# Front stage of a GNN kernel: edge MLP in groups of eight columns, the GCN projection ahead of the edge counts, and the counts unrolled with four row sets

**Profile.** How to read it: one execution, slowest core, us unless ns; L and a number is a source line. 1 busy time by engine, 2 the same in 40 slices (tenths; PEclk the granted TensorE clock), 3 DMA queues, 4 the chain that set the end, 5 groups by cost and what they waited for, 6 DMA issues and landing times. The chain is left out here.

```text
span 1622.7 us, 20423 instructions
## 1 busy us (share of the span) xinstructions
PE 1452.7 (90%) x5580; PEld 801.8 (49%) x5581; DVE 1047.0 (65%) x2123; ACT 528.5 (33%) x1407; POOL 847.8 (52%) x1008
## 2 busy tenths in 40 slices
PE   5987555897999999999899899899999969999995
PEld 3875222475666666667444344344444434444441
DVE  6875976554889889887754212389833428995341
ACT  4443000335777777775300111263100025410000
POOL 3777730125777777773025000255577725557774
PEclk9998999998999999999999999999999999999999
DMA  7000040004445445444450000047987732696776
GB/s 261 28 30 29 20 28 0 17 20 117 125 120 129 120 124 126 118 126 154 168 202 1 1 0 0 0 156 271 323 268 210 210 98 103 245 324 175 210 208 185
DMA packets 139286, 204.85 MB, mean 126 GB/s; under 512 B 72544, under 2 KB 74080, under 8 KB 139232
## 3 DMA queue, kind: packets, MB, share of 16 engines
q0 software_dynamic: 40832, 124.59, 26.3%
q1 hardware_dynamic: 98016, 79.52, 15.6%
q10 hardware_dynamic: 384, 0.07, 0.0%
HBM read 147.30 MB, written 56.83 MB: 126 GB/s over the span
## 5 line engine op out<-in xcount | busy, mean ns | idle before, releaser
L1475 DVE SCALAR_TENSOR_TENSOR counts_by_dst<-ps,comp,counts_by_dst 128x512 f32<-128x512 f32 x336 | 222.3, 743 | 32.3 <-ACT counts_by_src L1520 30.7
L1560 PE MATMUL ps<-basis,h_cols 128*128 128x512 f32 x512 | 223.0, 598 | 1.5 <-PEq L1155 1.5
L1054 ACT ACTIVATE hot_y<-hot,slot 128x128 f32<-128x128 f32 x608 | 184.9, 388 | 0.1
L951 POOL DMA_INDIRECT h_cols<-up_table,nodes x152 | 147.4, 970 | 44.0 <-issue 23.1
L1116 PEld LDWEIGHTS ps<-hot_y,msg 128*128 128x128 f32 x1216 | 159.7, 197 | 21.5 <-issue 1.4
L1116 PE MATMUL ps<-hot_y,msg 128*128 128x128 f32 x1216 | 162.3, 277 | 0.0
L1560 PEld LDWEIGHTS ps<-basis,h_cols 128*128 128x128 f32 x512 | 98.2, 192 | 124.5 <-issue 121.1
L661 POOL TENSOR_TENSOR rstd<-rstd,minus_half 128x1 f32<-128x1 f32 x32 | 17.4, 543 | 269.0 <-DVE rstd L652 269.0
L325 POOL DMA_INDIRECT edge_slots<-counts_by_dst,pos_i x112 | 117.1, 1045 | 55.1 <-issue 32.8
L1118 PE MATMUL ps<-hot_y,msg 128*128 128x384 f32 x304 | 124.1, 490 | 0.0
L1002 DVE TENSOR_TENSOR counts_by_dst<-counts_by_dst,ps 128x1024 f32 x77 | 93.9, 1220 | 41.4 <-PE ps L1118 40.9
(11 more groups left out here) (287 smaller groups left out, 2537.3 us busy)
## 6 DMA issues: line engine op xcount, KB each, us to landing
rel_table<-counts_by_dst SPq DMA_DIRECT2D x16, 1024.0 KB, 6.0
rel_table<-counts_by_dst SPq DMA_DIRECT2D x8, 1280.0 KB, 6.5
rel_table<-counts_by_src SPq DMA_DIRECT2D x4, 2048.0 KB
basis<-in_L_gnn_basis SPq DMA_DIRECT2D x8, 1024.0 KB, 10.2
rel_table<-counts_by_dst SPq DMA_DIRECT2D x8, 768.0 KB, 3.5
edge_slots<-zeros SPq DMA_DIRECT2D x10, 512.0 KB, 6.8
hidden<-edge_slots SPq DMA_DIRECT2D x76, 64.0 KB, 2.6
weights<-in_L_gnn_W SPq DMA_DIRECT2D x4, 1024.0 KB, 13.5
```

Source lines behind the costliest of these rows:

```text
L951: pool.indirect_dma_start(out=G[:, r, q, :], out_offset=None, in_=v.up_table, in_offset=bass.IndirectOffsetOnAxis(ap=nodes[r][:, q:q + 1], ...
L1054: last = act.activation(hot_y[b][:, q, m, :], hot[r][:, q, :], ACT.Copy, scale=slot[r][:, q, 4 + m:5 + m])
L1475: dve.scalar_tensor_tensor(row, ps[:, 4 * (t % 2) + b, :], comp[:, layer, k:k + 1], row, ALU.mult, ALU.add).then_inc(dve_mix, 1)
L1560: last = pe.matmul(ps[:, 4 * (t % 2) + b, :], hT[:, k, t * P:(t + 1) * P], basis[:, b, k, :], start=(k == 0), stop=(k == KT - 1))
```

**Starting point.**

| what | value |
|---|---|
| median of three runs (lowest, highest) | 1625.0 us (1623.22, 1630.14) |
| the profiled execution: time, span | 1624.37 us, 1622.7 us |
| busy share of the span: PE, DVE, ACT, POOL | 90%, 65%, 33%, 52% |
| PE busy, 20-us stretches from 20 to 140 us | 19.55, 16.08, 20.00, 16.96, 16.39, 15.27 us |
| scatters (L325), first and last start | 29.2, 221.6 us |
| count matmuls (L601), first and last start | 154.6, 287.4 us |
| DVE busy from 180 to 200 us (first counting pass) | 20.00 us of 20 |
| DVE busy from 240 to 260 us (second counting pass) | 12.74 us of 20 |
| one 128x1024 copy of the counts on ACT (L783) | 1.03 us |
| ACT busy from 160 to 220 us | 0.00 us |
| granted clock 40 to 60 and 140 to 160 us, else from 60 to 220 us | 0.83, 0.74, 1.00 |

**Computes.**

```python
edge_index = jnp.stack([src, dst])
h = jnp.maximum(_layernorm(x, axis=-1), 0.0)
x = x + _L0_gnn_ref(h, edge_index, L0_gnn_weight, L0_gnn_bias)   # GCN: normalised adjacency @ (h @ weight) + bias
...
# of the second layer (edge_feats is edge_attr_8, 17408 x 8; hidden width 64)
h = edge_feats
for W in (W_mlp1, W_mlp2, W_mlp3):
    h = SILU_2MOM * jax.nn.silu(h @ W / jnp.sqrt(jnp.float32(W.shape[0])))
```

**Change tried.** The edge MLP takes eight columns to a group (activations 512 wide in place of 256), and its buffers lie in rooms that are free at that time. Routing starts in the second round of the MLP in place of the fifth; VectorE builds the tile one-hots of eight columns in one instruction, and twelve lane one-hots may be ahead. The normalisation and its transposes move from the last eight rounds of the MLP to behind it, and the GCN projection moves there from the GCN block. The counting loops are unrolled; four source row sets rotate in place of two; registers with the bin numbers are loaded twenty at a time; ScalarE builds the target rows of two of three groups of eight tiles, as relu(1 - |target - place|). The second pass starts its row sets before the first pass is copied out. The rows for the scatter lie in the upper half of each count row, so that only the copy of the second pass waits for the scatters.

```diff
-    G = 4
-    ITERS = COLS // (2 * G)
+    G = 8
+    SETS_OF_COLS = COLS // G
+    ITERS = -(-SETS_OF_COLS // 2)
     GROUPS = 2 * BINS
-    INNER = 28 * G
+    FIT = N // 2 // ROW
+    INNER = FIT * BINS
+    assert COLS % G == 0 and INNER % G == 0
     HALF = N // 2
+    assert G // 2 * P == v.D
     SET = 4
     SETS = TILES // SET
-    STEPS = SETS // 2
-    CODES = 4
-    ROOT_AT = 4
-    NORM_AT = 9
+    HOT_RING = 4
+    OCT = 8
+    LANES = 12
+    OCTS = TILES // OCT
+    REGS = 20
+    assert TILES % OCT == 0 and PAIRS % 4 == 0
+    ROOT_AT = 3
...
+        h1, h2, h3 = ([v.h[:, 2 * n + b, :] for b in range(2)] for n in range(3))
+        payload = v.by_dst[:, :, HALF:HALF + FIT * ROW].rearrange("p a (j r) -> p a j r", r=ROW)
...
+        hot_room = sb("hot_room", [P, HOT_RING * SET * HALF // 2])
+        tile_hot = [hot_room[:, k * G * TILES:(k + 1) * G * TILES].rearrange("p (g t) -> p g t", t=TILES) for k in range(2)]
...
+        src_hot = [hot_room[:, b * SET * HALF // 2:(b + 1) * SET * HALF // 2].bitcast(BF16).rearrange("p (k n) -> p k n", n=HALF) for b in range(HOT_RING)]
...
+        def by_dve(g):
+            return g % 3 == 0
...
-            def codes(j):
-                if j >= CODES:
-                    dve.wait_ge(routed, j - CODES + 1)
-                dve.tensor_scalar(lane_hot[j % CODES][:], v.iota1[:], lane_f[:, j:j + 1], code[:, j:j + 1], ALU.is_equal, ALU.mult).then_inc(codes_set, 1)
-                dve.tensor_scalar(tile_hot[j % CODES][:], tile_no[:], tile_f[:, j:j + 1], None, ALU.is_equal).then_inc(codes_set, 1)
-
-            FIRST = 16
-            for j in range(FIRST):
-                codes(j)
+            def codes(g):
+
+                if g >= 2:
+                    dve.wait_ge(routed, G * (g - 1))
+                cols = slice(g * G, (g + 1) * G)
+                dve.tensor_tensor(tile_hot[g % 2], tile_no[:].unsqueeze(1).to_broadcast([P, G, TILES]),
+                                  tile_f[:, cols].unsqueeze(2).to_broadcast([P, G, TILES]), ALU.is_equal).then_inc(codes_set, 1)
+                for k in range(G):
+                    j = g * G + k
+                    if j >= LANES:
+                        dve.wait_ge(routed, j - LANES + 1)
+                    dve.tensor_scalar(lane_hot[j % LANES], v.iota1[:], lane_f[:, j:j + 1], code[:, j:j + 1], ALU.is_equal, ALU.mult).then_inc(codes_set, 1)
+
+            FIRST = 5
+            for g in range(FIRST):
+                codes(g)
             dve.wait_ge(v.x_in, 16)
             row_moments_dve(dve, v, norm_step)
-            for j in range(FIRST, 2 * FIRST):
-                codes(j)
+            for g in range(FIRST, 2 * FIRST - 1):
+                codes(g)
             dve.wait_ge(rooted, 1)
             dve.scalar_tensor_tensor(v.shift[:], v.moments[:, :, 0], -1.0, v.rstd[:], ALU.mult, ALU.mult).then_inc(norm_ready, 1)
-            for j in range(2 * FIRST, COLS):
-                codes(j)
-
-            step(dve.tensor_tensor(passed[:], pair_no[:].unsqueeze(2).to_broadcast([P, PAIRS, BINS]),
+            for g in range(2 * FIRST - 1, SETS_OF_COLS):
...
+            dve.wait_ge(slots_zeroed, 2 * 16 * zero_dmas)
+
+            def dst_hots(g):
+                tiles = slice(g * OCT, (g + 1) * OCT)
+                dve.tensor_tensor(hot_of(g * OCT, OCT), place_no[:].unsqueeze(1).to_broadcast([P, OCT, P]),
+                                  dst_h[:, tiles].unsqueeze(2).to_broadcast([P, OCT, P]), ALU.is_equal).then_inc(dst_set_dve, 1)
+
+            def src_hots(half, n):
+
+                at = half * SETS + n
+                if at >= HOT_RING:
+                    dve.wait_ge(hot_used, at - HOT_RING + 1)
+                for k in range(SET):
+                    t = n * SET + k
+                    dve.tensor_scalar(src_hot[at % HOT_RING][:, k, :], node_no[:, half * HALF:(half + 1) * HALF],
+                                      src_f[:, t:t + 1], None, ALU.is_equal).then_inc(src_set, 1)
+
+            for n in range(SETS):
+                if n % 2 == 0 and by_dve(n // 2):
+                    dst_hots(n // 2)
+                src_hots(0, n)
+            for n in range(HOT_RING):
+                src_hots(1, n)
+            dve.wait_ge(half_summed, 1)
+            for b in range(0, BINS, 2):
+                dve.tensor_copy(v.by_dst[:, b, 0:HALF], ps[:, b, :]).then_inc(kept_dve, 1)
+            for n in range(HOT_RING, SETS):
+                src_hots(1, n)
+            dve.wait_ge(half_summed, 2)
+            dve.wait_ge(scattered[0], 16 * INNER)
+            for b in range(0, BINS, 2):
+                dve.tensor_copy(v.by_dst[:, b, HALF:], ps[:, b, :]).then_inc(kept_dve, 1)
...
+                    for g in groups:
+                        act.wait_ge(pre_act[g % 2], 3 * i + layer + 1)
+                        act.activation(hout[g % 2], ps[:, 3 * (g % 2) + bank, :], ACT.Silu, scale=scale).then_inc(acted[g % 2], 1)
...
+            act.wait_ge(norm_ready, 1)
+
+            def keep_projected(t):
+                act.wait_ge(projected, t + 1)
+                act.activation(v.h[:, t, :], ps[:, PROJECTED[t % 3], :], ACT.Copy).then_inc(h_kept, 1)
+
+            for t in range(BINS + 2):
+                if t < BINS:
+                    act.activation(v.h[:, t, :], v.x[:, t, :], ACT.Relu, bias=v.shift[:, t:t + 1], scale=v.rstd[:, t:t + 1]).then_inc(h_ready, 1)
+                if 1 <= t <= BINS:
+                    act.wait_ge(turned, t)
+                    act.activation(v.hT[:, :, (t - 1) * P:t * P], ps[:, TURNED[(t - 1) % 2], :].rearrange("p (k n) -> p k n", n=P), ACT.Copy).then_inc(kept, 1)
+                if t >= 2:
+                    keep_projected(t - 2)
+
+            act.wait_ge(one_set, 1)
+            act.wait_ge(slots_zeroed, 2 * 16 * zero_dmas)
+            act.wait_ge(code_step, 4)
+            act.wait_ge(counts_ready, 3)
+            made = 0
+            for g in range(OCTS):
+                if by_dve(g):
+                    continue
+                for k in range(OCT):
+                    t = g * OCT + k
+                    act.activation(far[made % 2][:, k, :], place_no[:], ACT.Abs, bias=dst_s[:, t:t + 1], scale=-1.0).then_inc(far_set, 1)
+                act.wait_ge(far_set, OCT * (made + 1))
+                act.activation(hot_of(g * OCT, OCT), far[made % 2][:], ACT.Relu, bias=front_one[:, 0:1], scale=-1.0).then_inc(dst_set_act, 1)
+                made += 1
+            act.wait_ge(half_summed, 1)
+            for b in range(1, BINS, 2):
+                act.activation(v.by_dst[:, b, 0:HALF], ps[:, b, :], ACT.Copy).then_inc(kept_act, 1)
+            act.wait_ge(half_summed, 2)
+            act.wait_ge(scattered[0], 16 * INNER)
+            for b in range(1, BINS, 2):
+                act.activation(v.by_dst[:, b, HALF:], ps[:, b, :], ACT.Copy).then_inc(kept_act, 1)
...
-                    pe.wait_ge(codes_set, 2 * j + 2)
-                    pe.matmul(ps[:, ROUTED, 0:TILES], lane_hot[j % CODES][:], tile_hot[j % CODES][:], start=(j == 0), stop=(j == COLS - 1)).then_inc(routed, 1)
+                    pe.wait_ge(codes_set, (G + 1) * (j // G) + j % G + 2)
+                    pe.matmul(ps[:, ROUTED, 0:TILES], lane_hot[j % LANES], tile_hot[j // G % 2][:, j % G, :], start=(j == 0), stop=(j == COLS - 1)).then_inc(routed, 1)
...
+                per = 4 if i >= 1 else 0
+                for g in groups:
+                    pe.wait_ge(attr_cols, g + 1)
+                    for jj in range(G // 2):
+                        last = pe.matmul(ps[:, 3 * (g % 2) + 1, jj * P:(jj + 1) * P], w1[:, jj, :], attrT[g % 2][:], start=True, stop=True)
+                    last.then_inc(pre_act[g % 2], 1)
...
+            pe.wait_ge(packed, SETS_OF_COLS)
+            pe.wait_ge(v.weights_in[0], 32)
+            for t in range(BINS + 1):
+                if t < BINS:
                     pe.wait_ge(h_ready, t + 1)
-                    if t >= 1:
-                        pe.wait_ge(kept, t)
+                    if t >= 2:
+                        pe.wait_ge(kept, t - 1)
                     for k in range(v.KT):
-                        last = pe.transpose(ps[:, TURNED, k * P:(k + 1) * P], v.h[:, t, k * P:(k + 1) * P], v.ident[:])
+                        last = pe.transpose(ps[:, TURNED[t % 2], k * P:(k + 1) * P], v.h[:, t, k * P:(k + 1) * P], v.ident[:])
                     last.then_inc(turned, 1)
-                route(per)
+                    route(3)
+                if t >= 1:
+                    n = t - 1
+                    pe.wait_ge(kept, n + 1)
+                    if n >= 3:
+                        pe.wait_ge(h_kept, n - 2)
+                    for k in range(v.KT):
+                        last = pe.matmul(ps[:, PROJECTED[n % 3], :], v.hT[:, k, n * P:(n + 1) * P], v.w_gcn[:, k, :], start=(k == 0), stop=(k == v.KT - 1))
+                    last.then_inc(projected, 1)
             route(COLS)
 
-            pe.sem_inc(hot_used, 2)
-            pe.wait_ge(packed, 2 * ITERS)
```

(153 more changed lines are left out.)

93 lines of the change are left out of this document (25 added, 68 removed).

**After the run.** New time over old: 0.9909, so faster.

The kernel after took 1610.33 us (median of 5 runs, 1608.26 to 1613.44) against 1625.0 us before (median of 5 runs too, 1623.02 to 1630.14): a ratio of 0.9909, 95% interval 0.9887 to 0.9931. It is 14.7 us faster where 30 were forecast. The profiled execution's span is 1606.5 us against 1622.7 us.

The account below looks back on a forecast made before the run. VectorE was taken to bound the counts after the change. Counts ending about 20 us sooner and a GCN block 10 us quicker gave 1625 - 20 - 10 = 1595 us, range 1580 to 1612 us 8 times in 10.

Parts of the forecast that it names:

- Length of the counts: Counting stage: VectorE alone sets the pace, 52.5 us first pass, about 44 us second; 96 us in all, 37 less.
- Why the second pass was slow before: Second counting pass before the change: VectorE waits 21.8 us for TensorE because two row sets alternate too tightly.
- Turn between the passes: Between the two counting passes: the turn costs 4 us, while sixteen tiles made ahead save 5 us.
- Start of the counts: MLP with routing ends about 12 us sooner; with projection and transposes ahead, counts start near 172 us, 17 us later.
- GCN block: Without the projection, which hid 19.6 us of adjacency sums, the large product starts about 10 us sooner.
- ScalarE's target rows: First counting pass: ScalarE's twelve target groups fit beside the counts at an estimated 3.5 us each.
- The scatters: The scatters, the last at 221.6 us, and the read of the meta words still end before the counts do.
- The slower case that it named: MLP and routing end no sooner, counts stall, still 133 us, start 35 us later: 1650 us; slower by over 0.5%, chance 0.03.

**Why the prediction was wrong.**

The direction was right and the size was not: 1595 us forecast, 1610.33 measured, and 30 us of gain became 14.7.

**Length of the counts: this step failed.** It was forecast that VectorE alone sets their pace after the change (0.29 us a source row set, seven target groups of 1.21 us), 96 us in place of 133. They took 119. The sum left out TensorE's sequencer, which must load the bin number of each pair of tiles into a register, at 0.24 us a register in this stage. The unrolling put twenty of these into one load of 4.75 us. TensorE stands still for 2.8 to 4.8 us at each of the eight loads of the stage, and four row sets (16 x 0.29 = 4.6 us of VectorE's work) fill up meanwhile, so VectorE stops as well: from 165 to 300 us it waited 23.3 us for TensorE. Behind the pauses the granted clock is low (0.62 to 0.70 in three of the stretches of 10 us, against 1.00 in nearly all of them before) and a tile takes 0.43 us in place of 0.22. That is the main cause of the measured outcome: with four registers to a load and nothing else changed, VectorE waited 2.7 us, the counts took 100 us and the kernel 1585.1 us. With ten it took 1587.7 us. With the registers loaded only once (most sums then in wrong banks) it took 1592.4 us, some 4 us of it for the one long load ahead of the first tile. The prices of VectorE's rows were right: with four registers to a load it was busy in all of the 48 us from 160 to 208 us.

**Why the second pass was slow before: misread.** The prediction put the 21.8 us that VectorE waited for TensorE before the change down to two row sets that alternate too tightly, and expected four sets to remove the wait. In that pass TensorE paused 1.55 us after each eight tiles. The load of four registers (1.00 us) began as the matmuls ended, register operations followed it, and the matmuls began behind these, 1.1 us after the rows that they needed were ready. So the sequencer set that pace already, the term that the sum left out, and by this trace more row sets alone would not have shortened the pause; that was not tried. In the unrolled kernel with four registers to a load, where no loop branch lies before it, the load begins 0.9 us ahead of the end of the matmuls, and the pauses of this pass are 0.7 us at most.

How the 19 us lie, kernel after against the kernel with four registers to a load: first pass 217.2 - 160.7 = 56.5 us against 208.0 - 156.3 = 51.7; turn between passes 11.7 against 8.1 (216.1 - 208.0); second pass 51.0 against 40.5. In the second pass VectorE has no target rows to make, so the stalls show in full. No run separated the pauses from the lower clock, as each kernel without the long pauses had the higher clock nearly throughout, but the second pass can be estimated from its trace: its 152 tiles took 40 us of matmul time, where 152 x 0.22 = 33 us would do at the higher clock, and the pauses are 11 us. By this the lower clock is about 7 of the 10.5 us lost in the pass, and the pauses, part of which VectorE's own pace would have filled, the rest.

**Turn between the passes: mis-sized.** 4 us were forecast; it took 11.7, and 8.1 with four registers to a load, since VectorE finishes the row sets made ahead before it copies the banks.

**Start of the counts: mis-sized, in the kernel's favour.** It was forecast that MLP and routing end 12 us sooner and the projection with the transposes puts the counts 17 us later. The first count matmul came only 6 us later (160.7 against 154.6), of which 4 are the first long load. With four registers to a load it came at 156.3 us. MLP and routing were through 20 us sooner, not 12 (last matmul at 127.7 against 147.8): the matmuls of groups of eight are cheaper in sum, and the transposes of the features no longer lie between them. By the groups by line, MLP and routing kept TensorE busy for 102.9 us (19.3 + 33.1 + 9.1 + 41.4) in place of 118.4 (21.4 + 39.5 + 12.7 + 44.8).

**GCN block: about right.** 10 us sooner were forecast, 8.8 measured. But the 28.6 us that the projection takes ahead of the counts lie there nearly in series. With the projection alone moved back the kernel took 1598.1 us, 12 us less than with it ahead: the move cost more than it gave. The forecast had this cost in its sum.

**ScalarE's target rows: right.** 3.5 us a group were estimated, eight times 0.30 and 1.15 us make 3.6; ScalarE was done with them at 197 us, ahead of the pass's end at 217. With all groups on VectorE the kernel took 1618.3 us, 5 to 8 us more.

**The scatters** end at 228.6 us and the meta words are read before 250 us, inside the second pass, as forecast.

The forecast of 1595 us was thus two errors of opposite sign: counts 23 us too short, and a start 11 us too late. That they offset each other was luck: with the start right, the forecast would have been further off. The slower case that it named, counts that stall on instruction issue at 0.44 us a tile, was nearer to what happened (119 us for 304 tiles are 0.39); its start 35 us later does not follow from the forecast's own terms, 17 + 12 = 29 us.

**What to carry to other kernels.**

When an unrolled loop addresses by register, count the register loads as TensorE time and look at their longest piece, not only at their sum: a load hides behind the work handed on before it, 0.7 to 2.0 us in most cases here, and what is longer stops the engine, and the engines that feed it once their buffers are full. Size the load by the work ahead of it, not by the registers that are free. Where a view names an engine as the releaser, look when its result was ready: before the change it was ready 1.1 us before the matmul that was said to wait for it. Before moving work ahead of a wait, see what it hid beside in its old place: the projection cost 7 us there, and with it ahead of the counts these ended 20 us later.

**What the runs showed of the hardware.**

- In the counting stage a load of registers from SBUF took TensorE's sequencer 1.00 us for four, 2.41 us for ten and 4.75 us for twenty. In a later stage of the same kernels it took 0.33 us for four, from a table read at multiples of four elements; why was not tried.
- After pauses of 3.6 to 4.8 us the granted clock fell and the next matmuls of 512 bf16 columns, about ten, came every 0.43 us; after pauses of 0.4 to 0.9 us, and after those of 1.55 us in the kernel before, it was 0.22 to 0.26 us. Pauses of 1.9 to 2.0 us did both: of five in the kernel with ten registers to a load, one was followed by seven matmuls at 0.43 us. The Trainium skill ("TensorE: Matmul & The Clock Gate", section "Wait — 56ns, not 53.3ns?") has 426.7 and 215.7 ns for such a matmul at the two levels; the traces agree.
- TensorE's sequencer begins a load while matmuls handed on before it still run: the load of ten registers from 239.8 us began 2.0 us before they ended, that of twenty from 238.6 us 1.4 us; over all loads of twenty it was 0.7 to 1.9 us, and in the second pass of the kernel before, behind a loop branch, nothing in most cases.
